# Splitting the second half of the layer 0 to layer 1 transition into two groups of two blocks

### Which function is being tuned?

```python
h = maximum(layernorm(x), 0)
x = x + L0(h, adj)        # 4-head attention, softmax of scores clipped to -10..10,
                          # ctx @ Wo.T + bo + h, then a layer norm with gamma and beta
h = maximum(layernorm(x), 0)
x = x + L1(h, adj)        # graph attention:
                          #   Wh = h @ W; s = Wh @ a[:D]; d = Wh @ a[D:]
                          #   e = leaky_relu(s + d.T, 0.2), -inf where adj <= 0
                          #   elu(softmax(e) @ Wh)
h = maximum(layernorm(x), 0)
x = x + L2(h, adj)        # 4-head masked attention
h = maximum(layernorm(x), 0)
x = x + L3(h, adj, adj)   # 8-head graph attention with an edge prior (adj / largest adj)
```

### What was edited?

The last unit's scaling, the output projection, the statistics, the centring, the scaling and the normalisation of the second half are made for blocks 4 and 5 and for blocks 6 and 7 apart, and blocks 6 and 7 have a PSUM bank of their own. The first half is normalised by ScalarE, with a shift that GpSimd computes (minus mean times inverse deviation) instead of by VectorE. The maximum of `d` is taken in three pieces and joined by a fourth reduction. The warming products in the middle of the transition become 4 instead of 9. Of the edge masks, four stay ahead of layer 1's exponentials, and four run behind the second one: one at once and three among the copies of the values. Renumbered semaphore counts of later layers are left out of the diff, as is the relu of layers 0 to 2, which no longer writes an unused sum.

```diff
--- before.py
+++ after.py
@@ -52,10 +52,12 @@
 UNITS2 = T * H0
 EDGES_LATE = range(6, T)
 WARM1 = 9
+WARM1_FIRST = 4
 COPY_LAG, T_LAG, VALUES_LAG = 2, 1, 1
 PT_RING = 8
 RZ_AT, MULTIPLY_AT, PROJECT_AT, ADD_AT, STATS_AT = 8, 10, 10, 12, 13
 BLOCKS_IN_LOOP = 6
+PIECES1 = (range(0, 4), range(4, 6), range(6, 8))
 PIECES3 = (range(0, 4), range(4, 7), range(7, 8))
 
 CHUNKS3 = H3 * T // 4
...
@@ -228,7 +230,8 @@
         rstd, minus_half = (sb(n, [P, T]) for n in ("rstd", "minus_half"))
         minus_one = sb("minus_one", [P, H0])
 
-        dmax1 = sb("dmax1", [P, 2])
+        dmax1 = sb("dmax1", [P, len(PIECES1) + 1])
+        shift1 = sb("shift1", [P, T // 2])
         small1 = sb("small1", [P, 4, T])
         small2 = sb("small2", [P, 3, UNITS2])
...
@@ -288,6 +291,18 @@
         def block_at(b):
 
             return slice(b * P, (b + 1) * P)
+
+        def pieces1(k):
+
+            return slice(PIECES1[k][0] * P, (PIECES1[k][-1] + 1) * P)
+
+        def late_o0(b):
+
+            return slot[0 if b in PIECES1[1] else 1][:, HALF + b % 2 * P:HALF + (b % 2 + 1) * P]
+
+        def piece_at(k):
+
+            return (acc[:, 0, :], acc[:, 1, 0:2 * P], slot[1][:, HALF:HALF + 2 * P])[k]
 
         def pieces3(k):
...
@@ -456,17 +471,23 @@
                         pool.wait_ge(S["ctx0_added"], m - m // T - 1)
                     pool.tensor_tensor(ctx0[:, half], ctx0[:, half], part0[:, m % 2, :],
                                        ALU.add).then_inc(S["ctx0_added"], 1)
-            inverse_deviation(0)
-
-            for i in range(2):
-                inverse_deviation(1)
+            early = slice(0, T // 2)
+            isds[0] += 1
+            pool.wait_ge(S["var_ready"], isds[0])
+            pool.tensor_scalar(shift1[:], mv[:, early, 0], -1.0, None, ALU.mult)
+            link(pool.tensor_scalar(rstd[:, early], mv[:, early, 1], LN_EPS, None, ALU.add))
+            link(pool.tensor_tensor(rstd[:, early], rstd[:, early], minus_half[:, early], ALU.pow))
+            pool.tensor_tensor(shift1[:], shift1[:], rstd[:, early], ALU.mult).then_inc(S["isd_ready"], 1)
+            for _ in range(2):
+                for k in (1, 2):
+                    inverse_deviation_of(slice(PIECES1[k][0], PIECES1[k][-1] + 1))
             pool.wait_ge(S["s0_ready"], UNITS0)
-            pool.wait_ge(S["h_ready"], 4)
+            pool.wait_ge(S["h_ready"], 5)
             for c in range(T):
                 if c == 1:
...
@@ -674,54 +695,68 @@
                     if n:
                         values(n - 1)
                 pe.wait_ge(S["biased"], 1)
-                pe.wait_ge(S["e0_done"], UNITS0 - 2)
-                late = range(T // 2, T)
-                for b in late:
-                    bs = slice(b * P, (b + 1) * P)
-                    mm(slot[0][:, bs], ident[:], hn[:, bs], start=(b == late[0]), stop=False)
+                late = PIECES1[1:]
+                for k, blocks_of in enumerate(late):
+                    pe.wait_ge(S["e0_done"], UNITS0 - 2 + k)
+                    for b in blocks_of:
+                        mm(late_o0(b), ident[:], hn[:, block_at(b)], start=(b == blocks_of[0]), stop=False)
                 values(CHUNKS0 - 1)
 
                 pe.wait_ge(S["ctx0_added"], CHUNKS0 - NH - 1)
-                for b in late:
-                    bs = slice(b * P, (b + 1) * P)
-                    mm(slot[0][:, bs], ctx0[:, bs], wT[:, WO, :], start=False, stop=False)
-                pe.wait_ge(S["ctx0_read"], CHUNKS0)
-                for b in late:
-                    bs, of_half = slice(b * P, (b + 1) * P), slice(b * P - HALF, (b + 1) * P - HALF)
-                    last = mm(slot[0][:, bs], part0[:, (CHUNKS0 - 1) % 2, of_half], wT[:, WO, :],
-                              start=False, stop=(b == late[-1]))
-                last.then_inc(S["o0_psum"], 1)
+                for blocks_of in late:
+                    for b in blocks_of:
+                        mm(late_o0(b), ctx0[:, block_at(b)], wT[:, WO, :], start=False, stop=False)
+                for k, blocks_of in enumerate(late):
+                    pe.wait_ge(S["ctx0_read"], CHUNKS0 + k)
+                    for b in blocks_of:
+                        of_half = slice(b * P - HALF, (b + 1) * P - HALF)
+                        last = mm(late_o0(b), part0[:, (CHUNKS0 - 1) % 2, of_half], wT[:, WO, :],
+                                  start=False, stop=(b == blocks_of[-1]))
+                    last.then_inc(S["o0_psum"], 1)
 
             def layer1():
 
-                sums = acc[:].rearrange("p i c -> p (i c)")
-
-                def values(i):
-
-                    for t in range(i * T // 2, (i + 1) * T // 2):
+                def values(blocks_of):
+
+                    for t in blocks_of:
                         last = mm(psum[:, t // 4, t % 4 * 256:t % 4 * 256 + P + 1], hT[:, t * P:(t + 1) * P], w1[:],
                                   start=True, stop=True)
                     return last
 
-                for i in range(2):
-                    h_transposed(1, i, sums)
-                    if i == 0:
-                        pe.wait_ge(S["amax_t"], 1)
-                        nc.tensor.transpose(slot[1][0:1, 0:P], amax[:, 0:1], ident[:]).then_inc(S["amax_tr"], 1)
-                        pe.wait_ge(S["wa_ready"], 1)
-                    project_T(1, sums, wa1[:, 1:2].broadcast_to((P, P)), i).then_inc(S["d1_psum"], 1)
-                    project_T(1, slot[2], wa1[:, 0:1].broadcast_to((P, P)), i).then_inc(S["s1_psum"], 1)
-                    if i == 0:
-                        pe.wait_ge(S["o0_read"], NH)
-                    else:
-                        pe.wait_ge(S["adjf"], 1)
-                    last = values(i)
-                    if i == 0:
-                        pe.wait_ge(S["amax_row"], 1)
-                        mm(slot[1][:, 0:1], ones[0:1, :], amax[0:1, 1:2],
-                           start=True, stop=True).then_inc(S["amax_b"], 1)
-                        keep_clock(slot[1][:, HALF:HALF + P], WARM1)
-                last.then_inc(S["v1_psum"], 1)
+                def piece_transposed1(k):
+
+                    pe.wait_ge(S["h_ready"], 2 + k + 1)
+                    for at, b in enumerate(PIECES1[k]):
+                        last = nc.tensor.transpose(piece_at(k)[:, at * P:(at + 1) * P], hx[:, block_at(b)], ident[:])
+                    last.then_inc(S["hT_psum"], 1)
+
+                def terms(k):
+
+                    pe.wait_ge(S["hT_ready"], 2 + k + 1)
+                    mm(piece_at(k), wa1[:, 1:2].broadcast_to((P, P)), hT[:, pieces1(k)],
+                       start=True, stop=True).then_inc(S["d1_psum"], 1)
+                    mm(slot[2][:, pieces1(k)], wa1[:, 0:1].broadcast_to((P, P)), hT[:, pieces1(k)],
+                       start=True, stop=True).then_inc(S["s1_psum"], 1)
+
+                piece_transposed1(0)
+                pe.wait_ge(S["amax_t"], 1)
+                nc.tensor.transpose(slot[1][0:1, 0:P], amax[:, 0:1], ident[:]).then_inc(S["amax_tr"], 1)
+                pe.wait_ge(S["wa_ready"], 1)
+                terms(0)
+                pe.wait_ge(S["o0_read"], 2)
+                values(PIECES1[0])
+                pe.wait_ge(S["amax_row"], 1)
+                mm(slot[1][:, 0:1], ones[0:1, :], amax[0:1, 1:2], start=True, stop=True).then_inc(S["amax_b"], 1)
+                keep_clock(acc[:, 1, 0:P], WARM1_FIRST)
+                piece_transposed1(1)
+                pe.wait_ge(S["o0_read"], 3)
+                piece_transposed1(2)
+                terms(1)
+                terms(2)
+                pe.wait_ge(S["adjf"], 1)
+                values(PIECES1[1])
+                pe.wait_ge(S["dmax1_ready"], 1)
+                values(PIECES1[2]).then_inc(S["v1_psum"], 1)
                 keep_clock(acc[:, 0, 0:P], WARM1)
 
...
@@ -964,10 +999,22 @@
...
+
+            def piece_transposed1(k):
+
+                act.wait_ge(S["hT_psum"], 2 + k + 1)
+                go(hT[:, pieces1(k)], piece_at(k), ACT.Relu).then_inc(S["hT_ready"], 1)
+
+            def early_norm1():
+
+                act.wait_ge(S["isd_ready"], 4)
+                for b in PIECES1[0]:
+                    last = go(hx[:, block_at(b)], xs[:, block_at(b)], ACT.Identity, scale=rstd[:, b:b + 1],
+                              bias=shift1[:, b:b + 1])
+                last.then_inc(S["h_ready"], 1)
...
@@ -1055,10 +1102,13 @@
                 go(d1, dm1, ACT.Exp, scale=ALPHA).then_inc(S["c1_ready"], 1)
                 act.wait_ge(S["s1_shifted"], 2)
                 go(tB[:, HALF:N], tA[:, HALF:N], ACT.Exp, scale=-(1 - ALPHA)).then_inc(S["r1_ready"], 1)
+                edge_masks(range(4, 5))
                 view = psum[:, 0:2, :].rearrange("p s (k c) -> p (s k) c", c=256)
                 act.wait_ge(S["c1_ready"], 1)
                 for c in range(T):
                     go(v1[:, c, 0:P], view[:, c, 0:P], ACT.Copy, scale=d1[:, c:c + 1]).then_inc(S["v1_ready"], 1)
+                    if c in (2, 5, 7):
```

(121 more changed lines are left out.)

### Where does the old version spend its time?

How to read it: one execution, slowest core, us unless ns; L and a number is a source line. 1 busy time by engine, 2 the same in 40 slices (tenths; PEclk the granted TensorE clock), 3 DMA queues, 4 the chain that set the end, 5 groups by cost and what they waited for, 6 DMA issues and landing times.

```text
span 288.1 us, 5318 instructions; the slowest of 8 cores (286.0 to 288.1 us)
## 1 busy us (share of the span) xinstructions
PE 252.4 (88%) x2029; PEld 137.9 (48%) x2029; DVE 240.4 (83%) x438; ACT 205.6 (71%) x295; POOL 185.4 (64%) x131
## 2 busy tenths in 40 slices
PE   3988779899897889979999999999997498689885
PEld 3642122223134678946667777777764122122324
DVE  4387999998998588697997999999758989989953
ACT  1336857678759489755899889878545999689921
POOL 7483187575644500139999999999520699967950
PEclk9999999999999999999999999999999759687999
DMA  4899000000000020003440000000000000000001
GB/s 110 212 334 325 15 0 3 0 2 0 0 3 1 2 73 0 2 0 89 135 143 3 0 2 2 2 0 3 2 1 0 0 2 0 0 2 0 0 2 73
DMA packets 3912, 11.15 MB, mean 39 GB/s; under 512 B 688, under 2 KB 944, under 8 KB 3888
## 3 DMA queue, kind: packets, MB, share of 16 engines
q1 hardware_dynamic: 3600, 10.16, 11.3%
q10 hardware_dynamic: 288, 0.66, 0.8%
HBM read 10.29 MB, written 0.52 MB: 38 GB/s over the span
## 4 chain that ended last, share of the span: by engine, by line
PE 64%; DVE 21%; ACT 9%; issue 4%; POOL 2%; DVEq 0%; POOLq 0%; ACTq 0%
PE psum L524 11%; PE acc L924 8%; PE acc L773 6%; PE psum L751 6%; PE acc L658 6%; DVE ring L1626 3%; PE psum L736 3%; PE psum L634 3%; PE acc L736 2%; DVE maskB L1261 2%; DVE ring L1333 2%; ACT ring L1005 2%; PE acc L917 2%; PE psum L530 2%; DVE tiles L1626 1%
## 5 line engine op out<-in xcount | busy, mean ns | idle before, releaser
L510 POOL TENSOR_TENSOR tiles<-tiles,edge 128x1024 f32<-128x1024 f32 x20 | 46.8, 2378 | 18.2 <-ACT tiles L1162 18.2
L1005 ACT ACTIVATE ring<-psum 128x1024 f32<-128x1024 f32 x32 | 31.1, 1021 | 18.0 <-PE psum L642 18.0
L1475 DVE CUSTOM_DVE_ANT_0 ring<-psum,maskB 128x1024 f32<-128x1024 f32 x32 | 38.9, 1217 | 0.0
L457 POOL TENSOR_TENSOR xs<-xs,tC 128x512 f32<-128x512 f32 x13 | 20.1, 1548 | 27.4 <-DVE tC L1343 27.4
L1088 ACT ACTIVATE ring<-ring,small 128x1024 f32<-128x1024 f32 x32 | 36.7, 1146 | 0.2 <-DVE small L1475 0.2
L924 PE MATMUL acc<-tiles,v 128*32 128x512 f32 x128 | 34.9, 690 | 1.1 <-POOL tiles L510 1.1
L524 PE MATMUL psum<-ident,ring 128*128 128x128 f32 x256 | 33.6, 273 | 0.0
L524 PEld LDWEIGHTS psum<-ident,ring 128*128 128x128 f32 x256 | 29.4, 140 | 5.5 <-issue 1.9
L1626 DVE SCALAR_TENSOR_TENSOR ring<-psum,vn,edge 128x1024 f32<-128x1024 f32 x24 | 29.1, 1277 | 2.8 <-issue 1.4
L471 POOL TENSOR_SCALAR maskB<-v 128x1024 bf16<-128x1024 int32 x8 | 29.0, 3637 | 2.6 <-issue 1.3
L924 PE MATMUL acc<-ring,v 128*32 128x512 f32 x96 | 28.0, 751 | 1.1 <-DVE hT L1626 1.1
(11 more groups left out here) (275 smaller groups left out, 677.6 us busy)
## 6 DMA issues: line engine op xcount, KB each, us to landing
edge<-in_adjT SPq DMA_DIRECT2D x8, 512.0 KB, 12.7
v<-in_adj SPq DMA_DIRECT2D x8, 512.0 KB, 3.6
rows<-in_rows ACTq DMA_DIRECT2D x1, 640.0 KB, 9.1
xin<-in_x SPq DMA_DIRECT2D x2, 256.0 KB, 3.6
out<-xs SPq DMA_DIRECT2D x2, 256.0 KB, 2.1
wT<-in_matrices SPq DMA_DIRECT2D x1, 320.0 KB, 15.2
wT<-in_matrices SPq DMA_DIRECT2D x1, 256.0 KB, 4.7
w<-in_L_gnn_W SPq DMA_DIRECT2D x2, 64.0 KB, 14.9
```

The costliest lines, as they stand in the source:

```text
L510: pool.tensor_tensor(tile, tile, edge[:, n % T, :], ALU.mult).then_inc(S["p3_pool"], 1)
L1005: go(ring[:, u % RING, :], slot[slot0(u)], ACT.Exp, scale=SCALE).then_inc(S["e0_done"], 1)
L1475: v.tensor_tensor_reduce(out=ring[:, w % RING, :], in0=slot[1 - w % 2], in1=maskB[:, w // H0, :], scale=-SCALE, scalar=-FLOOR, op0=ALU.add ...
```

### How long did it take before?

| what | us |
|---|---|
| median of 3 runs (lowest to highest) | 290.96 (289.24 to 291.01) |
| the profiled execution, its time | 289.9 |
| its span on the slowest core, the other cores 286.0 to 287.4 | 288.1 |
| busy: TensorE, VectorE, ScalarE, GpSimd | 252.4, 240.4, 205.6, 185.4 |
| the second half is normalised (`hn<-xs,mv,rstd`, end) | 97.67 |
| layer 1's values are there (`psum<-w,hT`, last, end) | 102.04 |
| ScalarE's idle time before its second relu of layer 1 at 98.43 | 2.46 |
| ScalarE's idle time before the shifted exponential at 102.03 | 2.92 |
| the first half of layer 1's output is normalised (end) | 120.90 |
| TensorE's last product for layer 1 (end) | 121.74 |

### What was expected?

VectorE and short round trips were taken to bound the transition, then ScalarE in layer 1. A lead of -2.1 us and +2.6 us gave +0.5 us against 290.96: 291.5 us, range 289.5 to 292.8.

### Faster or slower?

Change in run time: +0.77%.

The changed kernel takes 292.48 us (median of ten, 291.67 to 293.82) against 290.27 us (288.88 to 292.48) for the kernel before: a ratio of 1.0077, 95% interval 1.0048 to 1.0106, or 2.2 us more. The profiled execution took 291.67 us, its slowest core 289.8 us.

The account below looks back on a forecast made before the run.

Parts of the forecast that it names:

- lead of the front part: Transition to layer 1's first tile: second half normalised at about 96.35, first tile at about 101.55 instead of 103.66, 2.1 us earlier.
- ScalarE becomes the limit: Layer 1: ScalarE works without a gap from 103.0 to 114.95; edge powers end at about 116.7, exponential starts 1.15 us later.
- the chain before: Transition before the change: normalisation by VectorE, transposes, relu, projections, values and shift of the second half, first tile at 103.66.
- the VectorE time that left: VectorE's four normalisations of the first half, 1.12 us at 88.69, counted as removed and now on ScalarE.
- second half's transposes start at 96.05: Mid-transition: nine warming products become four, 2.27 us to about 1 us, letting transposes start at about 96.05.
- +2.6 us for the masks: Four masks, 3.88 us, move from idle time into ScalarE's gapless stretch in layer 1; counted as +2.6 us.
- slack: Behind layer 1: TensorE's products would end at about 119.6, and their slack absorbs nothing more.
- The rival of the forecast: Order costs less than walked, or masks partly fall into gaps; half of 2.1 us survives, about 289.9 us; no separate chance.

### Why was the prediction right in its direction and main mechanism, and short in its size?

The forecast was 291.5 us against 290.96, +0.5 us, most likely within 1%. Measured were +2.2 us (292.48 against 290.27, ratio 1.0077, interval 1.0048 to 1.0106), inside the forecast range of 289.5 to 292.8 us and within 1%, which the interval just crosses. The size was wrong by a factor of four. Behind the miss are a lead of the front part that was put too high and a fall of TensorE's clock that was not in the sum. That the time still lies inside the range is in part luck: the upper end stood 1.8 us above the 290.96 us from which the forecast started (the median of three), the change was 2.2 us, and the median of ten of the kernel before came out 0.7 us lower.

**The main cause.** The change moves four edge masks, 3.88 us of ScalarE, from idle time ahead of layer 1's tiles into a stretch in which ScalarE has no gap. The exponential of layer 1's first half waits behind them and starts 1.44 us later (117.01 instead of 115.57), though the front part is 1.5 us ahead, and VectorE waits 3.09 us for it. TensorE has then finished layer 1's products and waits 2.27 us for the normalised rows. With these four masks moved alone in the kernel before, the ratio was 1.0117; with the rest of the change and three of the four masks back in idle time it was 0.9981. With the clock held at 1.00 in both kernels, the second half's residual addition came 38.5 us after the first half's statistics with the masks late and 36.05 us with three of them back, against 37.6 us before. So the late masks are the cause of the loss: they eat the front part's gain and 0.9 us more, and through the clock up to another 1.6 us on a core. The rest of the change is no loss.

**That ScalarE becomes the limit** and gives back all of the front part's lead was the core of the forecast, and it held: the exponential was expected at about 116.7 and came at 117.01.

**The lead of the front part was oversized.** It was put at 2.1 us (first tile at 101.55) and measured 1.5 us. Counted on the same core from the start of the first half's last statistics (`bnst<-xs` at about 85.8 us, ahead of the change), the first tile came after 16.24 to 16.26 us instead of 17.76 to 17.78. Two steps of the forecast made the difference of 0.6 us.

- It took the chain before to run over the second half alone and gave the first half no path of its own. In both kernels the chain that ended last runs over the first half and TensorE's queue until the second half's turn comes. The first half's normalisation now waits for a shift from GpSimd and takes 1.65 us on ScalarE (1.12 on VectorE), so it ends 1.24 us later. Most of this is made up for, since only one mask instead of four stands ahead of the relu, and it runs beside the transposes; 0.3 us are left, by which the terms, the values and the warming products start later. The forecast subtracted the VectorE time that left and did not ask when the same work would end on ScalarE.
- It let the second half's transposes start at 96.05. But the warming products ahead of them started at 95.41 in the kernel before, and four of the nine take about 1.0 us (2.27 us for all), so its own figures give 96.4. They ran from 95.59 to 96.75, and the transposes' weights were loaded at 96.47 and 96.69.

**With that lead the sum would have been 2.6 - 1.5 = +1.1 us; at full clock +0.9 us was measured.** The forecast's sum was -2.1 us for the lead and +2.6 us for the masks, after what slack there was. On the cores that kept their clock the second half's residual addition came 38.5 instead of 37.6 us after the statistics. With warming products (small products whose result nobody uses) in both of TensorE's long waits every core was at 1.00, and the kernel had a ratio of 1.0031 (1.0000 to 1.0062), which agrees with this 0.9 us without settling it alone.

**The clock was missing from the sum.** The forecast itself had the products ending at about 119.6 and the normalised first half at 122.05, and so a wait of TensorE of over 2 us; it took this as slack with no price. In the wait of 2.27 us the granted clock fell from 1.00 to 0.50 on five of eight cores, and the four projections behind it took 3.10 to 3.78 us instead of 1.98. On the slowest core the second half was normalised 2.5 us later than before, relative to the statistics, against 0.9 us on a core that kept its clock: 1.6 us for the clock. The time is that of the slowest core, and in eight of the ten executions the slowest core was one of the two to four with the lowest mean clock (0.947 or less over the span), so a fall on some cores is mostly paid in full. Warming products in this one wait alone gave a ratio of 1.0040 (1.0003 to 1.0077) against 1.0077, and all eight cores took 1.98 or 1.99 us for the projections. The Trainium skill, "TensorE: Matmul & The Clock Gate", section "HAM oscillation — how this bites in real kernels", describes such a loop: a wait between bursts of products throttles the array, and the next burst starts cold. This trace agrees, with the numbers just given, though here the wait is for the normalised rows. The section "What's actually happening" of the same page of the Trainium skill names two states, 1.2 and 2.4 GHz. The stretches at 0.50 and 1.00 agree with them; other figures, such as 0.96 from 120.0 to 122.4 us, are averages of a stretch in which the clock changed.

**The rival of the forecast**, that the masks would partly fall into gaps and half of the lead survive (289.9 us), did not come about: ScalarE was busy 10.54 of 10.60 us between 102.0 and 112.6.

**Where the split alone gains.** With three of the masks back in idle time the distance to the residual addition shrank by 1.57 us on five cores, but the time only by 0.2%, since the change has another long wait of TensorE, 1.70 us ahead of the first half's transposes and 0.69 us behind them, and the clock fell there on the other three. The kernel before had 0.20 and 1.64 us at these two places and kept its clock on all eight cores. With six warming products in the 1.70 us as well, all eight cores had the 1.57 us, and the kernel took 288.60 us, a ratio of 0.9949 (0.9916 to 0.9981).

What stays open: why a given core keeps its clock in a wait in which its neighbour loses it; which part of the rest of the change (the two groups, ScalarE's normalisation, the fewer warming products, the masks moved behind the first relu) brings how much of the 1.57 us, as they were not run apart; and why some cores reached the statistics up to 4.4 us later than others of their execution (89.42 against 85.01 in the one with masks in idle time and the warming products added), which lies ahead of the change.

### What carries over to other kernels?

Work moved off a busy stretch of one engine has to be followed to the place where it now stands: four masks cost nothing in ScalarE's idle time and 3.88 us of its time where it had no gap. When a walked schedule shows TensorE waiting some 2 us, put the clock into the sum as a possible cost, the work behind the wait at nearly twice its duration (3.78 instead of 1.98 us here), and count it for the slowest core even if only some cores would lose it. And when an operation moves to another engine, walk its own path to the next consumer, since an in-order queue lets the part that had slack hold up the part that was sped up.

### What did the runs show of the hardware?

Around a wait of 2.27 us (with 0.69 us behind the four transposes that follow), and around one of 1.70 us (likewise with 0.69 us), the granted clock of TensorE fell from 1.00 towards 0.50 on some cores while others kept it: on five of eight cores in the longer wait of the changed kernel, on all eight with the masks alone moved (2.27 and 0.78 us), and in the shorter one on none, three and one of eight in three executions. Waits of 0.20 and 1.64 us around the same transposes, in the kernel before and with the masks alone moved, left it at 1.00 on all eight cores of both executions. With eighteen small products (2.17 us of work) in the 2.27 us, and with twelve (1.50 us) in the 1.70 us, it was 1.00 on all eight cores in two profiled executions each. Four normalisations of 128x128 took 1.65 us on ScalarE with scale and bias from a column, against 1.12 us on VectorE.
